# Four slots for the vectors tile, filled three units ahead

### Which function is being tuned?

```python
neigh = gather(feats, inds)
gf = jnp.concatenate([jnp.broadcast_to(center, (B, N, k, C)), neigh - center], axis=-1)
...
scores = jnp.einsum('bihd,bjhd->bhij', qh, qh) / np.float32(np.sqrt(headdim))
attn = jax.nn.softmax(scores, axis=-1)
out = jnp.einsum('bhij,bjhd->bihd', attn, qh).reshape(B * N, k, total)
fused = out @ W_lin.T + b_lin
```

### What does the change do?

`vectors` gets four slots where it had two; `apart_points` keeps two, under a name of its own. GpSimd makes three units before its first probabilities, and then unit m+3 where it made m+2. Its wait for the apart copy is now for unit n-4, as are those for the scores and for the DMAs to `twice`.

```diff
-VSLOTS, HSLOTS, TSLOTS = 2, 2, 2
+VSLOTS, ASLOTS, HSLOTS, TSLOTS = 4, 2, 2, 2
+AHEAD = 3
...
         def apart_at(n, point):
-            return (n % VSLOTS) * APART + point * BLK + 2 * WIN
+            return (n % ASLOTS) * APART + point * BLK + 2 * WIN
...
             if n >= VSLOTS:
                 before = n - VSLOTS
                 engine.wait_ge(scores_ready, before + 1)
+                engine.wait_ge(apart_ready, before + 1)
                 engine.wait_ge(twice_in[before % TSLOTS], 64 * (before // TSLOTS + 1))
...
-            for n in range(2):
+            for n in range(AHEAD):
                 make_vectors(pool, gp, n)
...
             for m in range(NUNITS):
-                if m + 2 < NUNITS:
-                    pool.wait_ge(apart_ready, m + 1)
-                    make_vectors(pool, gp, m + 2)
+                if m + AHEAD < NUNITS:
+                    make_vectors(pool, gp, m + AHEAD)
                 pool.wait_ge(inv_ready, m + 1)
```

More of the change, by code:

```diff
@@ L1585, in program @@
         setup_constants(nc, g)
-        with nc.sbuf_tensor("vectors", [P, VSLOTS, UNIT * WIN], F16) as vectors,              nc.sbuf_tensor("apart_points", [P, VSLOTS * APART], F16) as apart,              nc.sbuf_tensor("by_head", [P, HSLOTS, HEADS, UNIT * WIN], F16) as by_head,              nc.sbuf_tensor("twice", [P, TSLOTS, 2, UNIT * WIN], F16) as twice,              nc.sbuf_tensor("w_undo", [P, 1], F32) as w_undo,              nc.sbuf_tensor("b_scaled", [P, 1], F32) as b_scaled,              nc.sbuf_tensor("zeros", [P, 512], F16) as zeros:
+        with nc.sbuf_tensor("vectors", [P, VSLOTS, UNIT * WIN], F16) as vectors,              nc.sbuf_tensor("apart_points", [P, ASLOTS * APART], F16) as apart,              nc.sbuf_tensor("by_head", [P, HSLOTS, HEADS, UNIT * WIN], F16) as by_head,              nc.sbuf_tensor("twice", [P, TSLOTS, 2, UNIT * WIN], F16) as twice,              nc.sbuf_tensor("w_undo", [P, 1], F32) as w_undo,              nc.sbuf_tensor("b_scaled", [P, 1], F32) as b_scaled,              nc.sbuf_tensor("zeros", [P, 512], F16) as zeros:
             g["w_undo"], g["b_scaled"] = w_undo, b_scaled
```

### Where does the old version spend its time?

The page is one execution under the profiler, slowest core; times in us unless marked ns, Lnnn a source line. Parts: engine busy times, 40 slices in busy tenths (PEclk is TensorE's granted clock), DMA queues, the critical chain, the costliest instruction groups (busy, mean ns, idle before and its releaser), DMA issues. The chain is left out here.

```text
span 2394.6 us, 135738 instructions
## 1 busy us (share of the span) xinstructions
PE 1339.6 (56%) x62417; PEld 1011.8 (42%) x62417; DVE 1181.2 (49%) x2801; ACT 658.8 (28%) x1244; POOL 781.6 (33%) x608
## 2 busy tenths in 40 slices
PE   4000755555555556555374666666666666612599
PEld 3000324444444445445223555555555555502244
DVE  6997744344444444444564454444544544545210
ACT  6100112222222222222122443444444444300100
POOL 2000014444444444444002444444444444325000
PEclk8555876767766776677796888888888888855799
DMA  6001423333333333333342333333333333242100
GB/s 215 20 0 23 101 75 79 88 86 86 83 92 87 86 88 81 95 79 90 84 91 66 85 89 82 94 86 84 92 81 92 89 82 86 59 139 57 36 0 18
DMA packets 130838, 188.27 MB, mean 79 GB/s; under 512 B 26000, under 2 KB 117616, under 8 KB 130736
## 3 DMA queue, kind: packets, MB, share of 16 engines
q1 hardware_dynamic: 127424, 173.55, 30.7%
q0 software_dynamic: 2896, 13.11, 1.7%
q10 hardware_dynamic: 416, 0.46, 0.1%
HBM read 49.72 MB, written 7.41 MB: 24 GB/s over the span
## 5 line engine op out<-in xcount | busy, mean ns | idle before, releaser
L945 DVE COPY apart_points<-vectors 128x960 f16<-128x960 f16 x176 | 210.4, 1196 | 836.9 <-POOL vectors L671 747.1
L671 POOL TENSOR_TENSOR vectors<-sorted_rows,centre 128x960 f16<-128x960 f32 x176 | 333.0, 1892 | 883.8 <-DMA twice<-vectors 856.5
L850 PE MATMUL ps_mapped<-w_near,twice 128*30 128x32 f16 (+1 forms) x22528 | 283.9, 204 | 392.4 <-DMA twice<-vectors 378.2
L768 ACT ACTIVATE mapped<-ps_mapped 128x512 f32<-128x512 f32 x528 | 302.7, 590 | 645.1 <-PE ps_mapped L850 645.0
L850 PEld LDWEIGHTS ps_mapped<-w_near,twice 128*30 128x30 f16 x22528 | 240.5, 105 | 423.2 <-issue 232.4
L740 POOL TENSOR_TENSOR probs<-exps,point_inv 128x480 f32<-128x480 f32 x352 | 377.9, 1095 | 18.5 <-DVE point_inv L995 18.5
L860 PE MATMUL ps_probsT<-ident,probs 128*128 128x128 f32 x1408 | 236.8, 308 | 82.8 <-POOL probs L740 66.9
L883 PE MATMUL outs<-probsT,mapped 128*32 128x30 f32 x16896 | 255.7, 216 | 4.4 <-issue 3.5
L837 PE MATMUL scores<-by_head,apart_points 128*30 128x40 f16 x16896 | 183.4, 195 | 127.0 <-DMA by_head<-vectors 113.8
L883 PEld LDWEIGHTS outs<-probsT,mapped 128*32 128x32 f32 x16896 | 235.2, 130 | 37.4 <-issue 29.9
L837 PEld LDWEIGHTS scores<-by_head,apart_points 128*30 128x30 f16 x16896 | 162.6, 100 | 157.0 <-issue 143.1
(11 more groups left out here) (242 smaller groups left out, 1454.5 us busy)
## 6 DMA issues: line engine op xcount, KB each, us to landing
twice<-vectors SPq DMA_DIRECT2D x704, 120.0 KB, 2.3
by_head<-vectors SPq DMA_DIRECT2D x704, 60.0 KB, 2.0
ordered<-orders_scratch SPq DMA_DIRECT2D x32, 512.0 KB, 8.1
centre<-feats_scratch SPq DMA_DIRECT2D x128, 64.0 KB
mixed<-feats_scratch SPq DMA_DIRECT2D x4, 1024.0 KB, 11.7
raw<-in_L_ffn_down_wq POOLq DMA_DIRECT2D x4, 896.0 KB, 4.8
raw<-in_L_ffn_gate_wq POOLq DMA_DIRECT2D x4, 768.0 KB, 6.8
raw<-in_L_ffn_up_wq POOLq DMA_DIRECT2D x4, 768.0 KB, 5.1
```

The costliest lines, as they stand in the source:

```text
L671: ins = eng.tensor_tensor(vectors[:, n % VSLOTS].rearrange("p (s c j) -> p s c j", s=STRIPS, j=WIN), rows, mids, ALU.subtract)
L768: sc.activation(mapped[:, n % 2, k * PER_MAP:(k + 1) * PER_MAP, :], ps_mapped[k % 2][:].rearrange("p (b o) -> p b o", o=O), ACT.Copy).then ...
L850: ins = mm(ps_mapped[k % 2][32 * h:32 * h + BLK, i * O:(i + 1) * O], twice[:, slot, h // 2, points], w_near[:, h, :], start=True, stop=Tru ...
L945: vec.tensor_copy(apart[:, at:at + UNIT * BLK].rearrange("p (c j) -> p c j", j=BLK)[:, :, 0:WIN], vectors[:, n % VSLOTS].rearrange("p (c j ...
```

### How long did it take before?

| what | value |
|---|---|
| time, median of 3 | 2397.47 us (2397.2 to 2401.23) |
| profiled execution | 2396.77 us, span 2394.6 us |
| PE busy | 1339.6 us (56%) |
| DVE busy | 1181.2 us (49%) |
| POOL busy | 781.6 us (33%) |
| ACT busy | 658.8 us (28%) |
| mean DMA load | 79 GB/s |
| PE matmuls of the unit loop, L837, L850, L860, L872, L883 | 183.4, 283.9, 236.8, 123.3, 255.7 us |
| DVE copy to `apart_points`, L945, 176 times | 210.4 us |
| idle of PE before L850, put down to the DMA of `twice` | 378.2 us |

### Did it help?

Change in run time: -22.9%.

The changed kernel takes 1848.83 us (median of 4; 1845.14 to 1850.59), against 2397.36 us for the kernel before. The ratio is 0.7707, with a 95% interval of 0.7693 to 0.7721: 548 us less. The forecast was 1930 us in a range of 1850 to 2040 us. The direction was right, but the time lies 1 us under the range and the saving was put 81 us too small.

A forecast was written before the change was run, and what follows sets the result against it. The prediction took the two-slot loop to set 8.9 us a unit, then the SyncE queue (first layer, 5.7) and TensorE (second, 6.8), mean 6.25. Saving 176 x (8.9 - 6.25), 466 us, gave 1930 us, range 1850 to 2040.

The forecast's parts named there:

- The loop, and that no other loop takes its place: Unit loops: vectors, by_head issues, twice issues and landing make the 8.8 to 8.9 us period; other loops need under 4 us.
- the 8.9 used in the sum: Period of a unit before the change, in us, from which the saving 176 x (8.9 - 6.25), 466 us, was taken.
- The queue in the first layer: SyncE queue, first layer: 4.97 us of issues plus 0.46 for centre loads, 5.4 us, holding units near 5.7 us.
- The allowance: First layer: some hand-over idle on top of the SyncE queue's 5.4 us a unit, giving near 5.7 us.
- TensorE in the second layer: Second layer: five matmul lines sum to 1083.1 us, 6.2 us a unit over both layers; this layer held near 6.8.
- The clock: TensorE, both layers: less idle may raise its granted clock and bring more gain; no size given.
- The strongest way to the other side: Unit loops: issues and landings stretch, or GpSimd slows VectorE, so the period stays 8.9 us: 2410 us; chance of slower 0.02.

### Why the prediction had the right direction and too small a gain

**The main cause.** Two slots of `vectors` closed a loop: GpSimd's vectors of unit n+1 (1.9 us), its four issues to `by_head` (2.45), then the four to `twice` of unit n behind them in the same queue (2.5), and 2 us until these landed, after which unit n+2 could be made in the slot of unit n. Together 8.8 us. The loop goes on by one unit in a turn, because the queue issues `by_head` of the next unit ahead of `twice` of this one, so 8.8 us was the period of most units, with no engine busy for more than 5.9 of it. Four slots opened it. With the slots alone and the old look-ahead the kernel took 1855.34 us, against 2395.13 us for the kernel before measured beside it; with the look-ahead alone and two slots 2391.26 us, and GpSimd still waited 862 us for the `twice` DMAs. So the loop is shown to be the cause, and the third unit ahead gives 0.4% on top. Whether two slots would do with another order in the queue, `twice` of a unit ahead of `by_head` of the next, no run here shows.

**The loop, and that no other loop takes its place: right.** The prediction added up the four parts to 8.8 to 8.9 us, and said that the loops left span two units and need under 4 us a unit. No run here measured that figure, but none of those loops held the units: GpSimd's wait for `twice` fell from 856.5 to 32.8 us. The mean periods before were 8.77 and 8.84 us, so the 8.9 used in the sum gave the change 16 us too much.

**The queue in the first layer: right, with an allowance too large.** The step was 4.97 us of SyncE's issues a unit and 0.46 us for the centre loads, 5.4 us, rounded up to 5.7 for idle between one issue and the next. Measured was 5.45 us. There was hardly any: 0.05 to 0.1 us between the queue's groups, which made a unit 5.12 us. One issue fewer a unit, with its data, brought the layer to 4.91 us. The allowance cost 88 x 0.25, 22 us. That 5.4 came so close is in part luck: the loads of two of the eight pairs are issued before the first unit, so they add 6 x 5.23 us over 88 units, 0.36 us a unit and not 0.46, and the gaps between the groups make up for the rest.

**TensorE in the second layer: the step that failed.** The prediction took TensorE's need as the sum of five groups of matmuls, 1083.1 us or 6.2 us a unit, and from it 6.8 us for the second layer. Measured was 5.89 us, 88 x 0.9 or 80 us of the miss. TensorE does set this layer's period; its need was put too high, for two reasons:
- The groups overlap. In the second layer of the kernel before, the five lines sum to 590.2 us, 6.7 us a unit; the union of their busy time, the windows' PE column, is 509.23 of 765 us, 5.9 us a unit. The sum of lines counted 0.8 us of every unit twice.
- The clock. TensorE was granted 0.86 of full speed there and 1.00 after, and 0.71 and then 0.94 in the first layer. These are means over stretches at 1.2 GHz and at 2.4 GHz: in the kernel before, 1710 to 1712 us stood at 0.50, behind 4.0 us in which TensorE did nothing, and 1716 to 1718 us at 1.00. Its busy time fell from 5.88 to 5.63 us a unit with the same matmuls. By the Trainium skill, "TensorE: Matmul & The Clock Gate", section "What's actually happening", the chip gates this clock by how busy the array was just before. The trace agrees: the clock rose where the idle went, from 33% idle to 4% in the second layer. How much of the 0.25 us is the clock's, no run separates. The prediction named this as a possible gain and gave it no number.

Less the 0.8 and the 0.25, the 6.7 us by lines would be 5.6 to 5.7; the rest of the measured 5.89 is 0.26 us a unit in which TensorE was idle. The three terms of the miss, 80 and 22 less 16, make 86 us, against 81 us by which the forecast was off. That TensorE now sets the second layer, as forecast, is shown by adding to it: six more matmuls of 512 columns a unit made TensorE busy for 1.03 us more and lengthened that layer's period by 0.93 us, but the first layer's by only 0.43 us for 1.19 us. The time was 1970.26 us, against 1848.83 without them.

**The strongest way to the other side did not come.** It had issues and landings stretch, or freed GpSimd work slow VectorE. The issues kept their length, 2.45 and 2.53 us a group, away from a layer's first units, and `twice` still landed in 1.9 us (559.48 to 561.38), at 138 GB/s in the first layer against 86 before. VectorE did meet GpSimd, in a new place (below). In the first layer their chain of vectors, `point_inv` and probabilities takes 5.16 us inside a pair, beside the queue's 5.12, so it lies close, but it does not hold the mean: with one issue fewer the layer went to 4.91 us.

### What carries over to other kernels?

Follow a buffer slot from its filling to its release, issues in one in-order queue included, and divide by the units that the loop spans: where this equals the period and no engine comes near it, another slot is the change to try first; filling earlier without it brought nothing here (2391.26 us against 2395.13). Here the period then became, nearly, the largest need of a single engine or queue; take an engine's need as the union of its busy time in a window of that stage, not as the sum of its lines, and expect it to shrink where the granted clock is below 1. A queue's need can be added up from its issues: here 5.4 us a unit against the 5.45 measured.

### What did the hardware show that had not been expected?

**Code that outgrows something.** Doubling 128 matmuls a unit brought the second layer of both kernels to 17.3 us a unit, three times the changed kernel's 5.89 us, with 9.26 and 9.40 MB of instruction traffic in place of 0.62 MB. The body of TensorE's loop, two units long, has 736 matmuls in the second layer as it is, and 992 doubled. In the first layer it has 608 and 864 doubled, and the 864 cost in part: 9.0 us a unit in the changed kernel where it was 5.45, and 9.6 where it was 8.77 in the kernel before. Six long matmuls a unit, the same order of array time, left that traffic at 0.62 MB and cost 121 us instead of some 1300. If the length of the body decides, as is likely but not shown, it turns between 736 and 864 matmuls; what it is that no longer holds the loop, the runs do not show. To load TensorE in an experiment, use few long matmuls.

**VectorE beside GpSimd.** The cast to `centre_in` takes 0.20 us as its median in both kernels. In the first layer after the change it now falls beside GpSimd's vectors and lasts until they end. Timeline of the kernel after:

```profile
799.28 1.90 POOL L673 TENSOR_TENSOR vectors<-sorted_rows,centre 128x960 f16<-128x960 f32 x1
799.39 1.85 DVE L1005 CAST centre_in<-centre 128x96 f16<-128x96 f32 x1
...
801.16 0.47 DVE L990 TENSOR_REDUCE row_sum<-exps 128x32 f32<-128x320 f32 x1
...
802.23 0.41 DVE L946 COPY apart_points<-vectors 128x960 f16<-128x960 f16 x1
```

The cast started at 799.39 and ended at 801.24, the vectors at 801.18. The copy to `apart_points` had the reverse fate: before, it ran beside the probabilities and took 1.20 us as its median, and after it takes 0.40, ahead of them. The Trainium skill, "SBUF — State Buffer", section "Terms", says that the two engines share a pair of ports held for a full instruction, the loser blocked. The cast's row agrees with it, and so does the copy's length. Not every VectorE operation is held up: the two that read `outs` beside the vectors (804.57 and 804.89 us) took their usual 0.40 and 0.39 us. Over the whole kernel the copies went from 210.4 to 77.7 us and the casts from 37.5 to 114.4, and together these make the fall of VectorE's busy time, from 1181.2 to 1128.0 us. No run here was made to price either.
